# Moving VectorE's copies of the turned features and one-hots ahead of the message product in a graph attention kernel

**Profiler page.** One profiled execution on the slowest core, in us unless ns is written; L12 is line 12 of the kernel. 1 busy time (PEld: TensorE's weight loads), 2 busy tenths in 40 slices (PEclk: granted clock), 3 DMA queues, 4 the chain that ended last, 5 costly groups with the idle time before them and its releaser, 6 DMA issues. The chain is left out here.

```text
span 2046.9 us, 48241 instructions
## 1 busy us (share of the span) xinstructions
PE 1563.5 (76%) x9945; PEld 1305.7 (64%) x9945; DVE 1247.1 (61%) x2694; ACT 186.8 (9%) x738; POOL 1540.4 (75%) x1636
## 2 busy tenths in 40 slices
PE   6988877777778777878776867777777767777776
PEld 4767666566666666766665656666666656666665
DVE  6769666566566566565565665655555555555555
ACT  3331000000000000000000000000000000000000
POOL 7777777777777777777777777777777777777776
PEclk9999788788687778777778787867777777767766
DMA  8654333333333333333333333333333333333332
GB/s 191 159 128 115 96 98 98 91 97 97 91 96 97 91 97 97 91 97 93 95 96 92 96 97 91 97 92 91 97 89 89 96 91 90 92 90 95 92 91 63
DMA packets 248405, 201.83 MB, mean 99 GB/s; under 512 B 137125, under 2 KB 220665, under 8 KB 247995
## 3 DMA queue, kind: packets, MB, share of 16 engines
q0 software_dynamic: 52000, 103.98, 20.1%
q10 hardware_dynamic: 65884, 56.02, 9.4%
q1 hardware_dynamic: 130236, 39.30, 8.2%
HBM read 182.69 MB, written 19.62 MB: 99 GB/s over the span
## 5 line engine op out<-in xcount | busy, mean ns | idle before, releaser
L524 POOL DMA_INDIRECT acc<-kv_table,idx_slot x1172 | 1109.1, 946 | 357.8 <-issue 343.4
L524 POOL DMA_INDIRECT kv<-kv_table,idx_slot x369 | 349.1, 946 | 112.7 <-issue 111.1
L1301 PE MATMUL wide<-msg,onehot 128*64 128x64 f32 x1664 | 160.6, 248 | 293.3 <-DVE shift L1020 286.3
L1286 PE MATMUL bank_pair<-qx_win,onehotT 128*128 128x128 f32 x1664 | 337.9, 371 | 31.3 <-DMA qx_win<-qx_table 23.9
L1248 PE MATMUL bank_pair<-w_edge,attrT 128*128 128x128 f32 x1664 | 357.5, 382 | 0.0
L1301 PEld LDWEIGHTS wide<-msg,onehot 128*64 128x64 f32 x1664 | 130.5, 156 | 349.0 <-DVE shift L1020 278.6
L1248 PEld LDWEIGHTS bank_pair<-w_edge,attrT 128*128 128x128 f32 x1664 | 303.8, 274 | 68.3 <-issue 68.3
L1286 PEld LDWEIGHTS bank_pair<-qx_win,onehotT 128*128 128x128 f32 x1664 | 319.0, 285 | 37.5 <-DMA qx_win<-qx_table 27.6
L1310 PE MATMUL wide<-msg,onehot 128*64 128x64 f32 x1664 | 197.9, 258 | 131.8 <-ACT carry L653 118.6
L1009 DVE TENSOR_TENSOR msg<-acc,wide 128x512 f32<-128x512 f32 x155 | 106.6, 688 | 261.2 <-ACT wide L648 243.2
L1310 PEld LDWEIGHTS wide<-msg,onehot 128*64 128x64 f32 x1664 | 145.7, 159 | 168.1 <-ACT carry L653 135.2
(11 more groups left out here) (115 smaller groups left out, 1281.4 us busy)
## 6 DMA issues: line engine op xcount, KB each, us to landing
attr<-in_edge_attr ACTq DMA_DIRECT2D x207, 256.0 KB
acc<-kv_table SPq DMA_DIRECT2D x1536, 0.5 KB
acc<-kv_table ACTq DMA_DIRECT2D x1536, 0.5 KB
acc<-kv_table,idx_slot POOLq DMA_INDIRECT x1176, 2.6
kv<-kv_table ACTq DMA_DIRECT2D x1056, 0.5 KB
qx_win<-qx_table SPq DMA_DIRECT2D x416, 32.0 KB
kv<-kv_table SPq DMA_DIRECT2D x480, 0.5 KB
out<-out_win SPq DMA_DIRECT2D x416, 16.0 KB
```

The source lines that it names most:

```text
L524: pool.indirect_dma_start(kv[k][:, t, :], None, kv_table, bass.IndirectOffsetOnAxis(idx_slot[k][:, t:t + 1], 0)).then_inc(kv_gathered[k], 16)
L1286: last = nc.tensor.matmul(qe_ps[s][:, 2 * g * F:2 * (g + 1) * F], onehotT[s][:, g, :], qx_win[k % QX][:, 0:HALVES, :].rearrange("k h f -> ...
L1301: last = nc.tensor.matmul(win_ps[lower, :], onehot[k % HOT][:, g, 0, :], msg[k % 2][:, g, 0, :], start=g == 0, stop=first and g == G - 1)
```

**Timings so far.**

| | us |
|---|---|
| median of 3 runs | 2045.32 (2045.31 to 2045.43) |
| profiled execution, its own time | 2049.26 |
| its span | 2046.9 |
| PE busy | 1563.5 (76%) |
| DVE busy | 1247.1 (61%) |
| POOL busy | 1540.4 (75%) |
| ACT busy | 186.8 (9%) |

**Task.**

```python
score = Kh[src] * Qh[dst] * inv_sqrt_d * Eh          # (edges, 8 heads, 8)
score = jnp.exp(jnp.clip(score.sum(-1, keepdims=True), -5.0, 5.0))
msg = Vh[src] * score
wV = jax.ops.segment_sum(msg, dst, num_segments=n)
...
h = jnp.maximum(_layernorm(x, axis=-1), 0.0)         # Qh, Kh, Vh come from h, Eh from edge_attr
x = x + wV
```

**Modification.** In the main form of the kernel the two copies of block s+1 move from the end of VectorE's step to the middle of `weigh`, between the clip of block s-1 and its product of V and weights. The first block after the start keeps its copies at the old place, and the last blocks have none to make.

```diff
-            def messages(sup, rounds, k, missing=0, fetches=None, ahead=True):
+            def turned(sup, k, slot_used):
+                dve.wait_ge(attrT_done, sup + 1)
+                if slot_used:
+                    dve.wait_ge(e_done, sup - 1)
+                nc.vector.tensor_copy(attrT[k % 2][:], attrT_ps).then_inc(attrT_copied, 1)
+                dve.wait_ge(onehotT_done, sup + 1)
+                if slot_used:
+                    dve.wait_ge(qe_done, sup - 1)
+                nc.vector.tensor_copy(onehotT[k % 2][:], onehotT_ps).then_inc(onehotT_copied, 1)
+
+            def messages(sup, rounds, k, missing=0, fetches=None, ahead=True, turns=True):
...
-                weigh(sup, kv[k], qe_ps[k % 2].rearrange("p (t f) -> p t f", f=F), msg[k % 2])
-
-            def weigh(sup, rows, q, messages_out):
+                weigh(sup, kv[k], qe_ps[k % 2].rearrange("p (t f) -> p t f", f=F), msg[k % 2], k if turns else None)
+
+            def weigh(sup, rows, q, messages_out, turned_slot=None):
...
                 nc.vector.tensor_scalar(clipped[:], logits[:], CLIP, -CLIP, ALU.min, ALU.max).then_inc(clip_done, 1)
 
+                if turned_slot is not None:
+                    turned(sup + 2, turned_slot, True)
                 dve.wait_ge(weight_done, sup + 1)
...
                     build_onehot(k + 2, (k + 2) % HOT, k + 2 >= HOT)
-                    turned(k + 1, k + 1, k >= 1)
+                    if k == 0:
+                        turned(1, 1, False)
...
                         build_onehot(sup + 2, (k + 2) % HOT, True)
-                        turned(sup + 1, k + 1, True)
...
-                    messages(sup - 1, rounds, before, TILES - len(SHORT_TILES) if sup - 1 == SHORT else 0, i, k == 0)
+                    messages(sup - 1, rounds, before, TILES - len(SHORT_TILES) if sup - 1 == SHORT else 0, i, k == 0, sup + 1 < NSUPER)
...
-                    if sup + 1 < NSUPER:
-                        turned(sup + 1, k + 1, True)
```

More of the change, by code:

```diff
@@ L1064, in add_half @@
                 nc.vector.tensor_tensor(out_win[s][rows, :], win_ps[rows, :], qx_win[k][rows, HALVES, :], ALU.add).then_inc(win_added, 1)
[L1066 to L1074, removed]
             with dve.If(any_outside(dve) < 1):
```

**Forecast.** GpSimd's gathers were taken as the bound; TensorE's work, 2.1 us idle and late carries made 9.5 us per block against an affordable 9.4, so 186 x 0.1 = 19 us late: 2064 us, range 2042 to 2110 us.

**Effect.** The edit cost 10.9% of the run time.

| | before | after |
|---|---|---|
| median | 2045.37 us | 2273.05 us |
| span of the profiled execution | 2046.9 us | 2271.4 us |
| PE busy | 1563.5 us | 1779.5 us |
| DVE busy | 1247.1 us | 1232.9 us |
| POOL busy | 1540.4 us | 1536.7 us |

The ratio is 1.109 (95% interval 1.1076 to 1.1103): slower by 228 us. From the page of the changed kernel: TensorE's busy time, two rows of the 40 slices, and the chain of waits that ended last, by engine.

The account below looks back on a forecast made before the run.

Parts of the forecast that it names:

- The bound and what moved: GpSimd's gathers bound the kernel at about 9.8 us per block; moved VectorE copies make TensorE idle an estimated 2.1 us per block.
- the size of TensorE's work per block: TensorE's busy time per block, taken as 7.1 us in one stretch and 6.6 us in another, at clocks 0.75 and 0.81.
- its ring: TensorE's work per block plus 2.1 us idle: 8.7 to 9.2 us, put at 9.5 us with ScalarE's late carries.
- the late carries: ScalarE's carries hold TensorE further, taking the cycle per block from 8.7 to 9.2 us up to 9.5 us.
- The forecast loss of 19 us: 186 blocks after 300 us, each late by 0.1 us: 9.5 us against the 9.4 us the kernel can afford.
- The prediction's way to the other side: Cycle settles at 9.2 us or less as ScalarE's carries come earlier; time stays 2045 us; no change had chance 0.40.

**Why the prediction had the direction and missed the size.**

- **The bound and what moved: right.** The prediction said that the gathers on GpSimd bound the kernel, that the change removes no work, and that the copies in front of the message product make TensorE idle from the end of its turns (transposes) to its next sums, by an estimate of 2.1 us per block of edges. The trace shows this gap at 2.18 us in block after block. Before the change nothing was to be won on TensorE: with ten products that nobody reads added to each block the old kernel takes 2045.54 us at a clock of 0.937.
- **The step that failed: the size of TensorE's work per block.** The prediction added this work and the gap to the length of one cycle, its ring: 9.5 us per block with an allowance. It read the work from the trace before, 6.6 and 7.1 us, at clocks of 0.81 and 0.75, and carried it into the new order as if the clock stayed. It measured 8.0 us (312.77 us of work for 39.2 blocks), since the clock fell to 0.67. With 2.18 us idle the ring is 10.2 us, and it, not the gathers, now sets the pace; before, the last 186 blocks took 9.4 us each. So 186 blocks that are 0.8 us longer, about 150 us, and the five blocks by which the kernel is behind at 300 us, about 51 us, account for some 200 of the 228 us; the rest is not taken apart. TensorE's busy time rose by 216.0 us of the 224.5 us by which the span rose, with the same products.
- **The second term that failed: the late carries.** An allowance of 0.3 us per block or more for ScalarE's late carries (copies of partial sums, for which TensorE's second sums wait) made the forecast slow at all: it took the ring from 8.7 to 9.2 us up to 9.5. In the changed kernel TensorE waits 0.3 us for them in the whole run, of 3.2 us idle ahead of those sums; before it was 118.6 of 131.8 us. By the work at the old clock, 7.1 + 2.18 = 9.3 us, the ring would have kept pace with 9.4 us. The forecast loss of 19 us rested on a cost that went away, and the real one on a cost that was not in the sum: that the direction came out was luck. The prediction's way to the other side, carries that come earlier and a time of 2045 us, had the carries right and missed the clock as well.
- **The main cause: the granted clock of TensorE.** The loss of 228 us comes from TensorE's clock, which falls to 0.67 from about 160 us on, while before it was 0.76 after 300 us. The order of the changed kernel gathers TensorE's idle time into one gap per block, with nearly the same total (456.4 us before, 464.7 us after, ahead of the three groups of products that wait). With the copies left at the new place and the gap filled by ten products that nobody reads, the clock is 0.928 and the kernel takes 2045.65 us: the whole loss is gone. The waiting is not the loss: with the bias product left out (0.60 us per block at the low clock) the gap stays, 497.2 us in all, the clock is 0.78, and the time is 2046.93 us. With only one of the two copies moved the clock is 0.78 too and the time 2045.98 us. These two are one run each.
- **Two levels, one third of the time at the high one.** The expansion of the edge features takes 2.08 us at the 1.2 GHz level and 1.16 us at 2.4 GHz. A mean granted clock of 0.67 of full speed is (0.67 - 0.5)/0.5 = a third of the time at the higher level. At about 1000 us that third begins about the turns, runs through the gap and ends in the next sums. So most of it falls on time in which TensorE computes nothing, and the expansions, the costliest products, run slow. Four stretches of the changed kernel show it, in the expansion to Q, in the turns, in the gap and behind the next sums (length, busy us of TensorE and the others, clock third from the end):

```profile
1007.50:1008.00 0.50, 0.50 (x4) 0.50 (x4) 0.00 (x0) 0.01 (x1) 0.40 (x1) 0.50 0.01 1
1008.50:1009.00 0.50, 0.50 (x7) 0.50 (x5) 0.16 (x1) 0.00 (x0) 0.20 (x2) 1.00 0.04 8
1010.00:1010.50 0.50, 0.00 (x0) 0.00 (x0) 0.50 (x2) 0.00 (x0) 0.40 (x1) 1.00 0.53 110
1012.00:1012.50 0.50, 0.50 (x5) 0.38 (x4) 0.50 (x3) 0.00 (x0) 0.47 (x1) 0.50 0.19 41
```

The fall shows soon after the blocks begin (a stretch of before, then of after):

```profile
160.00:180.00 20.00, 18.33 (x156) 15.73 (x156) 18.41 (x41) 2.29 (x11) 15.12 (x17) 0.91 0.44 123
```

```profile
160.00:180.00 20.00, 15.82 (x90) 13.62 (x90) 10.47 (x24) 1.08 (x6) 15.12 (x16) 0.66 0.33 89
```

The Trainium skill, page "TensorE: Matmul & The Clock Gate", section "HAM oscillation — how this bites in real kernels", describes a loop whose products stop once in every iteration, so that each iteration starts again at the low clock, and keeping TensorE fed as the remedy. The traces here agree on the remedy: the clock is 0.67 with the gap in every block and 0.92, from 600 to 1000 us, with it filled. They differ in the detail: the waits of that loop are given as about 3 to 5 us and the gap here is 2.18 us, and the gap and the first sums behind it still stand at the high level, the products that follow at the low one.

- **What stays open.** Why the clock stays low for this ring and not for one that is a little shorter. Less work by 0.60 us or one copy of 0.68 us taken out of the gap brings the clock back to 0.78 and the time to within 2 us of before. A second bias product (more work by 0.60 us at the low clock) leaves the time at 2273.8 us, and one more copy on VectorE, which makes the gap 2.51 us, makes it 2299.33 us. Two rules were tried, that any other length of the cycle frees the clock and that the gap alone sets it, and neither fits both sides. The kernel without the bias product does fall to 0.66 at first, but it does not stay there:

```profile
160.00:180.00 20.00, 15.37 (x88) 14.01 (x88) 10.93 (x25) 1.18 (x6) 15.12 (x17) 0.66 0.32 87
200.00:300.00 100.00, 71.60 (x532) 64.45 (x533) 66.57 (x147) 7.91 (x37) 75.58 (x81) 0.83 0.36 98
```

No run moves the turns, which stand directly ahead of the gap in all of these kernels, so their part in it is open too.

**What to carry to other kernels.**

Where a reorder makes TensorE wait once in every iteration of a loop, its busy time per iteration must not be carried over from the old trace: price the iteration at both clock levels, and if the slow one is over what the real bound allows, count on that case with a good share of the chances. Look not only at how much TensorE idles but at where, and at who must finish before whom: a copy moved into the idle time of its own engine can stand in the way of another. A few products that nobody reads, put into the gap, are a quick test of whether the clock is the cause.

**What the runs showed of the hardware that was not expected.**

- The same products with nearly the same total idle time ran at a mean clock of 0.782 with the idle time in three places and at 0.690 with it in one gap of 2.18 us per block. The one place does not decide it by itself: without the bias product, 497.2 us of idle time in that place went with 0.779.
- The response to a small edit was not in proportion: 0.60 us less work per block took 226 us off, 0.60 us more added nothing that can be measured (ratio 1.1119, 1.1086 to 1.1151, against 1.109, 1.1076 to 1.1103), as TensorE then ran a larger part of its work at the high level (the other products of the blocks took 1770.5 us in all instead of 1853.9).
- TensorE did more and finished sooner: with ten more products in each of 207 gaps it was busy 1771.2 us instead of 1779.5, and the kernel took 2045.65 us instead of 2273.05.
